# The first feed-forward layer's split operands: f16 pairs in place of fp32r pairs

**Profile.** One profiled execution on the slowest core, in us unless ns is written; L12 is line 12 of the kernel. 1 busy time (PEld: TensorE's weight loads), 2 busy tenths in 40 slices (PEclk: granted clock), 3 DMA queues, 4 the chain that ended last, 5 costly groups with the idle time before them and its releaser, 6 DMA issues.

```text
span 261.4 us, 6574 instructions; the slowest of 8 cores (256.8 to 261.4 us)
## 1 busy us (share of the span) xinstructions
PE 235.4 (90%) x2508; PEld 179.6 (69%) x2508; DVE 145.5 (56%) x458; ACT 153.7 (59%) x421; POOL 91.1 (35%) x140
## 2 busy tenths in 40 slices
PE   6446887888889999699999999999999999999993
PEld 5423554455568888586478888865788887599961
DVE  1678577877884466447996665468736402800013
ACT  2615586667697768657669678776767631032310
POOL 6224478388485655780323120213110100000000
PEclk9999999999999999889999999999999999999998
DMA  7965688514515665342022200000100000110002
GB/s 134 239 190 115 150 228 276 145 43 110 134 44 147 160 182 157 86 141 64 0 82 64 60 4 0 3 0 3 64 20 3 1 3 0 40 43 0 3 0 80
DMA packets 12191, 21.01 MB, mean 80 GB/s; under 512 B 2240, under 2 KB 2240, under 8 KB 12160
## 3 DMA queue, kind: packets, MB, share of 16 engines
q1 hardware_dynamic: 12160, 20.59, 29.4%
HBM read 13.38 MB, written 2.10 MB: 59 GB/s over the span
## 4 chain that ended last, share of the span: by engine, by line
PE 66%; DVE 12%; DMA 8%; ACT 5%; issue 3%; POOL 3%; SPq 1%; DVEq 0%; ACTq 0%
PE f_bank L793 30%; PE f_bank L808 9%; PE t_bank L844 7%; PE o_bank L899 7%; DMA y<-in_L_ffn_w 6%; PE s_bank L874 4%; PE t_bank L831 3%; DVE masked L646 3%; DMA ctx_sb<-in_ctx 2%; PE m_bank L772 2%; PE m_bank L740 2%; ACT probs_t L493 2%; PE m_bank L761 2%; POOL w_q L449 1%; ACT queries L511 1%
## 5 line engine op out<-in xcount | busy, mean ns | idle before, releaser
L646 DVE CUSTOM_DVE_ANT_0 masked<-s_bank,mask 128x256 f32<-128x256 f32 (+1 forms) x128 | 60.6, 487 | 29.5 <-PE s_bank L874 28.5
L493 ACT ACTIVATE probs_t<-t_bank 128x256 f32<-128x256 f32 (+1 forms) x128 | 54.6, 434 | 10.8 <-PE o_bank L899 7.0
L470 ACT ACTIVATE hq<-f_bank,b_sb 128x256 fp8e4<-128x256 f32 x64 | 30.3, 473 | 45.9 <-PE f_bank L793 45.7
L436 POOL TENSOR_SCALAR_AFFINE_SELECT probs_t<-probs_t 128x512 f32<-128x512 f32 x48 | 31.1, 663 | 62.8 <-ACT probs_t L493 62.8
L874 PE MATMUL s_bank<-keys,queries 96*128 96x256 f16 (+1 forms) x128 | 40.2, 318 | 5.1 <-DVE nmax L646 3.1
L500 ACT ACTIVATE masked<-masked,nbias 128x256 f32<-128x256 f32 (+1 forms) x80 | 44.2, 553 | 0.8 <-DVE nbias L646 0.6
L793 PE MATMUL f_bank<-xt_hi,w_lo 128*128 128x256 f32 x256 | 44.0, 294 | 0.0
L793 PE MATMUL f_bank<-xt_hi,w_hi 128*128 128x256 f32 x256 | 43.9, 294 | 0.1
L793 PE MATMUL f_bank<-xt_lo,w_hi 128*128 128x256 f32 x256 | 43.7, 293 | 0.0
L844 PE MATMUL t_bank<-queries,keys 128*128 128x128 f16 x320 | 41.0, 227 | 3.0 <-ACT probs_t L493 2.6
L899 PE MATMUL o_bank<-probs_t,ctx_sb 128*32 128x128 f32 x640 | 35.0, 287 | 1.9 <-POOL probs_t L436 1.9
(11 more groups left out here) (81 smaller groups left out, 274.4 us busy)
## 6 DMA issues: line engine op xcount, KB each, us to landing
y<-in_L_ffn_w SPq DMA_DIRECT2D x20, 256.0 KB, 3.0
hq<-in_L_ffn_w SPq DMA_DIRECT2D x12, 256.0 KB, 4.1
ctx_sb<-in_ctx SPq DMA_DIRECT2D x8, 256.0 KB, 6.7
x<-in_x SPq DMA_DIRECT2D x8, 256.0 KB, 6.8
out_y<-y SPq DMA_DIRECT2D x8, 256.0 KB, 2.0
queries<-packed_q SPq DMA_DIRECT2D x14, 128.0 KB, 2.3
keys<-packed_k SPq DMA_DIRECT2D x12, 128.0 KB, 2.3
queries<-packed_q SPq DMA_DIRECT2D x14, 64.0 KB, 2.0
```

Source lines behind the costliest of these rows:

```text
L436: nc.gpsimd.affine_select(out=corner, in_=corner, compare_op=ALU.is_ge, fill=0.0, base=0, pattern=[[0, GRP], [-1 if before else 1, P]], ch ...
L470: nc.scalar.activation(hq[:, f, s % 2, :], f_bank[(f + 1) % 2][:, 0:HALF * P], ACT.Relu, bias=b1_sb[:, f:f + 1], saturate=False).then_inc( ...
L493: nc.scalar.activation(probs_t[:, u % PROBS, h % GRP, 0:width * P], tile[:, 0:width * P], ACT.Exp, scale=SCALE).then_inc(expt_done, 1)
L646: nc.vector.tensor_tensor_reduce(masked[:, m % 3, 0:width * P], tile[:, 0:width * P], mask[:, col:col + width * P], scale, BIG, ALU.add, A ...
```

**Timings so far.**

- time, median of 3 runs: 262.65 us (261.72 to 263.38)
- profiled execution: its time, and its span on the slowest core: 263.15 us, 261.4 us
- TensorE products, busy: 235.4 us, 90% of the span
- TensorE weight loads, busy: 179.6 us, 69%
- VectorE, ScalarE, GpSimd, busy: 145.5, 153.7, 91.1 us (56%, 59%, 35%)
- chain that ended last, by engine: TensorE 66%, VectorE 12%, DMA 8%, ScalarE 5%, GpSimd 3%
- first layer's products (L793) on that chain: 30% of the span

**Reference program.**

```python
h = relu(einsum('bsd,hd->bsh', x, w1) + b1)          # H = 2048, D = 512
hq = float_quantize(h, 4, 3)                          # fp8 with 3 mantissa bits
out = einsum('bsh,dh->bsd', hq, float_quantize(w2, 4, 3)) + float_quantize(b2, 5, 10)
out = float_quantize(out, 5, 10)
# the whole:
x = x + tanh(g_xattn) * local_attention(layernorm(x), ctx, ctx)   # 16 heads, window of 128 either way
x = x + tanh(g_ffn) * ffn(layernorm(x))
```

**Modification.** Both parts of w1 and of the rows are f16 tiles instead of fp32r ones. The first layer's products so read two-byte weights and two-byte columns; their number, order and shapes stay. w1 is scaled by 16 on the way: ScalarE does it as it writes the high part, and GpSimd scales the staged tile in place, in an instruction of its own ahead of each subtraction (128 x 256 elements, 32 of them, followed by a wait of GpSimd on its own semaphore). The ReLU takes the factor out with its scale.

```diff
+W1_SCALE = 16.0
...
-        w1_hi = sb("w1_hi", [P, DC, F], F32R)
-        w1_lo = sb("w1_lo", [P, DC, F], F32R)
+        w1_hi = sb("w1_hi", [P, DC, F], F16)
+        w1_lo = sb("w1_lo", [P, DC, F], F16)
...
-        xt_hi = sb("xt_hi", [P, DC, 2, HALF, P], F32R)
-        xt_lo = sb("xt_lo", [P, DC, 2, HALF, P], F32R)
+        xt_hi = sb("xt_hi", [P, DC, 2, HALF, P], F16)
+        xt_lo = sb("xt_lo", [P, DC, 2, HALF, P], F16)
...
                             pool.wait_ge(w1_hi_done, f + 1)
                             rows = slice(part * DC // 2, (part + 1) * DC // 2)
+                            nc.gpsimd.tensor_scalar(w1_stage(f)[:, rows], w1_stage(f)[:, rows], W1_SCALE, None,
+                                                    ALU.mult).then_inc(w1_scaled, 1)
+                            pool.wait_ge(w1_scaled, 2 * f + part + 1)
                             nc.gpsimd.tensor_tensor(w1_lo[w1_tile(f)][:, rows], w1_stage(f)[:, rows],
-                                                    w1_hi[w1_tile(f)][:, rows].bitcast(F32), ALU.subtract
-                                                    ).then_inc(w1_lo_done, 1)
+                                                    w1_hi[w1_tile(f)][:, rows], ALU.subtract).then_inc(w1_lo_done, 1)
...
                             nc.scalar.activation(hq[:, f, s % 2, :], f_bank[(f + 1) % 2][:, 0:HALF * P], ACT.Relu,
-                                                 bias=b1_sb[:, f:f + 1], saturate=False).then_inc(hq_done, 1)
+                                                 bias=b1_sb[:, f:f + 1], scale=1 / W1_SCALE,
+                                                 saturate=False).then_inc(hq_done, 1)
...
-                        nc.scalar.activation(w1_hi[w1_tile(f)], w1_stage(f), ACT.Copy).then_inc(w1_hi_done, 1)
+                        nc.scalar.activation(w1_hi[w1_tile(f)], w1_stage(f), ACT.Identity, scale=W1_SCALE).then_inc(w1_hi_done, 1)
...
                     nc.vector.tensor_tensor(xt_of(xt_lo, n), m_bank[:].rearrange("p (c t) -> p c t", c=DC),
-                                            xt_of(xt_hi, n).bitcast(F32), ALU.subtract).then_inc(xt_lo_done, 1)
+                                            xt_of(xt_hi, n), ALU.subtract).then_inc(xt_lo_done, 1)
```

More of the change, by code:

```diff
@@ L21 @@
 F32 = mybir.dt.float32
-F32R = mybir.dt.float32r
 F16 = mybir.dt.float16
@@ L222, in flamingo_block @@
         w2_landed = [sem(f"w2_landed{i}") for i in range(2)]
+        w1_scaled = sem("w1_scaled")
         w1_hi_done, w1_lo_done, w2_done = sem("w1_hi_done"), sem("w1_lo_done"), sem("w2_done")
```

**After the run.** The changed kernel takes 267.87 us (266.71 to 268.61), against 263.0 us (261.72 to 263.38) for the kernel before: a ratio of 1.02, 95% interval 1.0145 to 1.0255. It is slower by about 2%. The profiled execution took 267.25 us, with a span of 265.5 us on its slowest core.

The account below looks back on a forecast made before the run. From about 133 us TensorE was taken to carry the chain almost alone, the first layer's products its largest part. The sum was 262.65 - 6.4 - 0.7 + 1.0 = 256.5 us, range 253.5 to 260.5.

Parts of the forecast that it names:

- The gain on TensorE: First layer's products from about 133 us on: f16 products of 256 columns at 109 ns, 6.4 us less in all.
- The gain in the first pass: First pass: w2 loads and GpSimd's casts bind 83 to 109 us; 60 to 70 products after 108 us give 0.7 us.
- The price of a scaling: On GpSimd, each of 32 scalings of 128x256 costs 0.35 to 0.75 us, 11 to 24 us in all.
- the charge for the scalings: Most scalings fall into GpSimd's idle time, 65% of the span; those beside w1 subtractions on the chain cost 1.0 us.
- The named way to a slower end: Scalings between GpSimd's casts delay w2 loads and mask selections by 0.75 us through 16 pieces: 267.5 us; slower 0.07.

**Why the prediction was wrong.**

The forecast was 256.5 us, faster by 2.5%, and the kernel took 267.87 us, slower by 2%.

The main cause: the change puts 32 instructions of 0.86 us on GpSimd, 27.6 us in all, and they fall into the stretch from 23 to 124 us in which GpSimd's order of work also holds the mask selections, the query and key subtractions, and the casts that free the w2 buffers. With the f16 operands kept and these scalings and their waits taken out (which leaves the low parts unscaled and the sums other numbers), the kernel took 254.45 us; with the fp32r operands kept and the scalings put in, it took 275.75 us; the kernel before, run beside these two, took 262.26 us. The scalings so cost about 13 us (275.75 - 262.26 = 13.5 with fp32r operands; with f16 ones the ratios to the kernel before, 1.02 and 0.972, differ by 0.048, 12.6 us), and the f16 operands are worth about 8 (262.26 - 254.45 = 7.8 without the scalings; with them the ratios 1.0516 and 1.02 differ by 0.032, 8.3 us).

- **The gain on TensorE was right.** The forecast took f16 products of 256 columns at 109 ns in place of 119 to 121 and summed 6.4 us over the three passes that TensorE bounds. Eight products take 0.88 us (110 ns), the last 192 take 21.13 us in place of 23.29, and from the second layer's first product to the end the time fell from 141.8 to 135.3 us, 6.5 us. The price came from rows at other widths and held at 256 columns. The weight loads of the same products fell from 193 to 98 ns. The Trainium skill, "TensorE: Matmul & The Clock Gate", section "Weight-path perf modes — Fast Weight Load (FWL) and DoubleRow", says that the fast weight load is on only where the input type is not FP32; the two durations agree, though no run here tells whether the weight load or the wide columns made the fp32r product 119 ns.

- **The gain in the first pass was set too low.** The forecast gave it 0.7 us, for 60 to 70 products after 108 us, because the w2 loads bound it ahead of that; the trace has 48 products there, some 0.5 us at 10 ns each. With f16 operands and no scalings the second layer starts at 116.3 us instead of 119.6. Of these 3.3 us, 1.1 are a stretch of TensorE at its lower level near 111 us, which the profiled core had in the kernel before, after TensorE had waited 1.85 us for a selection: two groups of eight products took 1.25 and 1.71 us there in place of 0.95. With f16 and no scalings the profiled core had none. The rest is not separated.

- **The price of a scaling was too low.** The forecast put 128 x 256 fp32 elements between half a cast of 512 (0.35 us) and the two-operand subtraction of 256 (0.75 us), taking a one-operand form to be cheaper: 11 to 24 us in all. It takes 861 ns, longer than the subtraction behind it (694 ns), and the 32 take 27.6 us.

- **The step that failed is the charge for the scalings.** The forecast said that most of them fall into GpSimd's idle time, 65% of the span, and charged 1.0 us. They cost some 13. The 65% is an average over the whole span: of GpSimd's 170 idle us in the kernel before, 120 lie behind 120 us, where it has little to do and no scaling can go. From 40 to 80 us, where half of the scalings go, GpSimd was already busy 27.4 us (68%), and its 12.6 idle us came in short waits: 7.0 for the layer norm's variance, 3.6 for the softmax, 1.9 for ScalarE's high parts of w1. The 16 scalings due there are 13.8 us, more than that; 15 of them ran in the stretch and GpSimd was busy 36.8 of 40 us, 92%. The waiting then turned round: the other engines waited for GpSimd, which worked through scalings and subtractions in its order, 22 of the 32 scalings before TensorE's first product that reads w1. The attention's value products waited 7.2 us for mask selections where they had waited 1.9 us. The delay is not a price per instruction. With a scaling for only one half of each w1 tile, 16 in all, GpSimd was busy 82% of the same stretch and the kernel took 257.04 us, some 3 us above none; the other 16 cost some 9.5 us more.

- **The named way to a slower end was the right one, but it was given too little weight.** It said that scalings between the casts delay the w2 loads and the selections, and put 12 us of loss against 7 of gain, 267.5 us. That is within 0.4 us of what was measured, in part by luck, since the path is close but not the same: it counted 16 delays among the w2 pieces, from 83 us on, whereas of the 10.6 us of delay 7.5 had come before the first w2 cast (90.1 us against 82.6) and about 3 came in the w2 stretch (last cast at 125.2 against 114.9 us).

The lower granted clock of the changed kernel does not explain the loss. With f16 operands and no scalings the clock was 0.952 to 0.996 on the eight cores, and the kernel was 2.8% faster than before; with the scalings on fp32r operands the loss was there without f16. Nor does the clock of a core say when its second layer starts: in the changed kernel a core with 0.71 over the first 40 us got there at 126.7 us and one with 1.00 at 129.6, where all eight cores of the kernel before got there by 119.6. A small part of the loss does come with the clock, as a consequence of the waits: on the slowest core TensorE, after 2.7 us of waiting for a selection, had its lower level from 126 to 129 us (granted 0.50), and two groups of eight products took 1.71 and 1.35 us in place of 0.88, 1.3 us in all. Such a stretch had cost the slowest core of the kernel before 1.1 us.

**What to carry to other kernels.**

Before work is put into an engine's idle time, read that idle time in the stretch where the work will stand, and not over the whole span: add the new instructions to the busy time of that window, and where the sum fills it, count on everything behind them in that engine's order being late. Here 27.4 us of work and 13.8 us of scalings met in 40 us and the kernel lost; with half of the scalings the sum was 34.3 us, and most of the gain stayed. Even at the upper price that was forecast, 0.75 us, the sum would have been 39.4 of 40 us. The cost of work added to one engine's order is not even: here the first 13.8 us of it, in the whole kernel, cost some 3 us and the next 13.8 us some 9.5. An operand change that wins 10 ns on each of 768 products can be lost to its own preparation, so look first for an instruction that is already there to take the preparation in, as ScalarE's took the factor for the high part at no added time, or for an engine with room in that stretch; no run here moved the scaling of the low part.

**What the runs showed of the hardware that was not expected.**

- On GpSimd a multiplication of one fp32 operand by a constant, 128 x 256 in place, took 861 ns on average (847 to 979), more than the subtraction of two operands of that size with an f16 result (694 ns), and more than a cast of twice as many elements from fp32 to fp8 (638 ns). VectorE's layer norm, a subtraction and a multiplication by per-row values on twice the elements (128 x 512 fp32), took 688 to 696 ns in the kernel before. The Trainium skill, "GPSIMD Engine Reference", section "Engine selection", has GpSimd about twice as slow as VectorE for two-input operations and roughly at line rate for one-input ones. Against that, the one-input multiplication by a constant took longer here than the two-input subtraction.
- The same subtraction of a w1 half is about 8% shorter with an f16 second operand and result than with fp32 and fp32r: by the median 670 to 674 ns in the three kernels with f16, 729 to 732 ns in the two with fp32r. (The means, 694 against 752 ns, hold a few longer ones.)
